# Layer 1's queries, the last exponentials and columns, and the router's input in halves; 16 rows of the first two weights loaded first

## The diff under test

Layer 1's transposed layer-norm output is transposed into two banks, copied, projected and rounded (high and low part) in two halves of 128 tokens. The exponentials of the last two heads are made first for the columns of key half 0 of both heads, then for those of key half 1, and the weighting of the last four heads waits for each separately. The bias matmuls of the output projection stand behind that weighting, and a run of warming matmuls there is gone. The last four heads' sums (`pvs[:, 1]`) are evacuated, transposed and divided in halves of the tokens, with one reciprocal for each half. The router's and first expert's input (`x3h`, `x3T`) is evacuated in halves. Some counts of warming matmuls are lower. At the start ScalarE's queue issues 16 rows of the query weights and 16 of the key weights of layer 0 ahead of the constants; the other 112 rows follow at the places where the whole loads were.

```diff
@@ -51,7 +51,7 @@
         "first": (0, 10), "top": ((2, 2, 1), (2, 3, 1)), "tail": (2, 0),
-        "on": (4, 4), "onT": 3, "left": 3, "k1": 4, "k1_rows": 2, "chain": 4, "chain2": 4, "ffn": 4, "sum": 5, "stats": 4, "root": 4, "norm": 4,
+        "on": (3, 3), "onT": 2, "left": 3, "k1": 4, "k1_rows": 2, "chain": 4, "chain2": 4, "ffn": 4, "sum": 5, "stats": 4, "root": 4, "normed": 2, "norm": 2,
         "qproj": 3, "x3": 2}
...
@@ -185,10 +185,12 @@
         Z = (bank(7, 0, 128), bank(6, 0, 128))
-        WTURN = (4, 6)
+        WTURN = ((bank(4, 0, 128), bank(4, 128, 256)), (bank(6, 0, 128), bank(0, 0, 128)))
         KBANK = {0: (3, 4, 5, 6), 1: (0, 1, 6, 7)}
         QBANK = (7, 2, 0, 1)
-        QUERIES = (bank(1, S, 2 * S), bank(4, 0, S))
+        QUERIES = ((bank(1, S, 2 * S),), (bank(4, 0, 128), bank(5, 0, 128)))
+        LNT = {"lnx": (bank(1, 0, 128), bank(1, 128, S)), "lny": (bank(1, 0, 128), bank(6, 0, 128)), "lnz": (bank(7, 0, 128), bank(5, 0, 128))}
...
@@ -242,11 +244,11 @@
             for name, dst, src in (
-                    ("x_in", xin[:], x), ("ctx_in", cin[:], ctx_in), ("q0_in", wqo[0][:, 0:512], qo0[:, 0:512]), ("ffn_w_in", wfr[:], w_ffn)):
+                    ("x_in", xin[:], x), ("ctx_in", cin[:], ctx_in), ("q0_in", wqo[0][16:, 0:512], qo0[16:, 0:512]), ("ffn_w_in", wfr[:], w_ffn)):
                 sp.dma_start(dst, src).then_inc(s[name], 16)
-            sp.wait_ge(s["k0_in"], 16)
-            sp.wait_ge(s["q0_in"], 16)
+            sp.wait_ge(s["k0_in"], 32)
+            sp.wait_ge(s["q0_in"], 32)
             for name, dst, src in (("v0_in", wkv[0][:, 512:], kv0[:, 512:]), ("v0_in", bv_row[:], late_in[:, 0:128]),
...
@@ -394,6 +396,8 @@
                     pe.wait_ge(s[f"exp{l}_sb"], 4 * t + 4)
+                elif t == NT - 1:
+                    pe.wait_ge(s[f"exp{l}_sb"], H + 2)
...
@@ -440,39 +444,35 @@
                 turn_weighted(l, 0)
+                weigh(l, 3, 0)
+                weigh(l, 3, 1)
...
                 for qt in range(2):
-                    pe.wait_ge(s[f"exp{l}_sb"], 14 + qt)
                     pe.matmul(Y[qt], ones[:], bias_row("bo", l), start=True, stop=False)
-                weigh(l, 3, 0)
-                weigh(l, 3, 1)
-                keep_warm(WARM["on"][l], 5)
                 turn_weighted(l, 1)
...
-                pe.wait_ge(s[f"pvs{l}_" + ("dve", "act")[tp]], 1)
                 for qt in range(2):
-                    last = pe.transpose(bank(WTURN[tp], qt * 128, qt * 128 + 128), pvs[:, tp, qt * 128:qt * 128 + 128], ident)
-                last.then_inc(s[f"pvT{l}_ps"], 1)
+                    pe.wait_ge(s[f"pvs{l}_" + ("dve", "act")[tp]], 1 + tp * qt)
+                    pe.transpose(WTURN[tp][qt], pvs[:, tp, qt * 128:qt * 128 + 128], ident).then_inc(s[f"pvT{l}_ps"], 1)
             def project(l):
-                keep_warm(WARM["on"][l], 0)
+                keep_warm(WARM["on"][l], 7)
                 for qt in range(2):
...
                     pe.transpose(ONT[qt], on[:, qt], ident).then_inc(s[f"onT{l}_ps"], 1)
-                keep_warm(WARM["onT"], 0)
+                keep_warm(WARM["onT"], 7)
                 pe.wait_ge(s[("o0_in", "qo1_in")[l]], 16)
...
-            def turn_normed(name, n):
+            def turn_normed(name):
                 for qt in range(2):
                     pe.wait_ge(s[f"{name}_sb"], qt + 1)
-                    last = pe.transpose(bank(n, qt * 128, qt * 128 + 128), xn[name][:, qt], ident)
-                last.then_inc(s[f"{name}T_ps"], 1)
+                    pe.transpose(LNT[name][qt], xn[name][:, qt], ident).then_inc(s[f"{name}T_ps"], 1)
...
@@ -482,8 +482,10 @@
                 pe.wait_ge(s[f"q{l}_dense"], 1)
-                pe.wait_ge(s[("lnx", "lny")[l] + "T_sb"], 1)
-                pe.matmul(QUERIES[l], dense["q", l][:], xnT[l][:], start=True, stop=True).then_inc(s[f"q{l}_ps"], 1)
+                n = len(QUERIES[l])
+                for part, dst in enumerate(QUERIES[l]):
+                    pe.wait_ge(s[("lnx", "lny")[l] + "T_sb"], part + 1)
+                    pe.matmul(dst, dense["q", l][:], xnT[l][:, part * S // n:(part + 1) * S // n], start=True, stop=True).then_inc(s[f"q{l}_ps"], 1)
...
@@ -507,14 +509,14 @@
-                pe.wait_ge(s["x3h_sb"], 1)
+                pe.wait_ge(s["x3h_sb"], 2)
                 pe.wait_ge(s["w1h_sb"], 8)
...
                 pe.wait_ge(s["router_w_in"], 16)
-                pe.wait_ge(s["x3T_sb"], 1)
+                pe.wait_ge(s["x3T_sb"], 2)
                 for qt in range(2):
...
@@ -674,18 +676,18 @@
             pe.wait_ge(s["lny_rstd"], 1)
-            keep_warm(WARM["stats"])
-            turn_normed("lny", 1)
+            keep_warm(WARM["normed"])
+            turn_normed("lny")
             keep_warm(WARM["norm"])
...
             keep_warm(WARM["qproj"], 2, 1)
-            pe.wait_ge(s["q1_hi"], 1)
+            pe.wait_ge(s["q1_hi"], 2)
             rows_settled()
...
                 spread("q", "hi", 1, t)
-            pe.wait_ge(s["q1_lo"], 1)
+            pe.wait_ge(s["q1_lo"], 2)
             spread_low(1, range(NT))
...
@@ -701,8 +703,8 @@
             pe.wait_ge(s["lnz_rstd"], 1)
-            keep_warm(WARM["stats"], 0)
-            turn_normed("lnz", 7)
+            keep_warm(WARM["normed"], 0)
+            turn_normed("lnz")
             keep_warm(WARM["x3"], 0)
...
@@ -743,12 +745,15 @@
-                act.wait_ge(s[f"{kind}{l}_ps"], 1)
-                act.activation(high[kind][:], src, ACT.Identity, bias=biasf[:, KIND[kind, l]:KIND[kind, l] + 1]).then_inc(s[f"{kind}{l}_hi"], 1)
+                n = len(src)
+                for part in range(n):
+                    act.wait_ge(s[f"{kind}{l}_ps"], part + 1)
+                    act.activation(high[kind][:, part * S // n:(part + 1) * S // n], src[part], ACT.Identity,
+                                   bias=biasf[:, KIND[kind, l]:KIND[kind, l] + 1]).then_inc(s[f"{kind}{l}_hi"], 1)
...
-                copy(dense[kind, 0][:].rearrange("p (t i d) -> p t i d", t=NT, i=4), features(w), wait, 16, f"{kind}0_dense")
+                copy(dense[kind, 0][:].rearrange("p (t i d) -> p t i d", t=NT, i=4), features(w), wait, 32, f"{kind}0_dense")
...
@@ -789,6 +794,15 @@
+            def last_exponentials(l):
+                for kt in range(2):
+                    a, z = columns_of(l, kt)
+                    for m in (H - 2, H - 1):
+                        act.wait_ge(s[f"kscores{l}_ps"], m + 1)
+                        act.activation(P[:, 1, m % 4, a:z], bank(key_bank(m), a, z), ACT.Exp, scale=SCALE).then_inc(s[f"exp{l}_sb"], 1)
...
@@ -810,14 +824,17 @@
                     topped(l, 6)
-                    exponentials(l, range(10, H))
+                    exponentials(l, range(10, H - 2))
+                    last_exponentials(l)
                     w1_high((0, 1))
...
                     topped(l, 6)
-                    exponentials(l, range(9, H))
+                    exponentials(l, range(9, H - 2))
+                    last_exponentials(l)
                     split_high(w2h, w2raw, 3, "w2_in", "w2h_sb")
-                copy(pvs[:, 1], WV[1], f"weighed{l}_ps", 4, f"pvs{l}_act")
+                for qt in range(2):
+                    copy(half(pvs[:, 1], qt), half(WV[1], qt), f"weighed{l}_ps", 4, f"pvs{l}_act")
                 if l == 0:
...
@@ -841,7 +858,9 @@
-            for name, dst, src in (("cst_in", cst[:], cst_in), ("rows_in", rows_raw[:], rows_in), ("k0_in", wkv[0][:, 0:512], kv0[:, 0:512])):
+            for name, dst, src in (("q0_in", wqo[0][0:16, 0:512], qo0[0:16, 0:512]), ("k0_in", wkv[0][0:16, 0:512], kv0[0:16, 0:512]),
+                                   ("cst_in", cst[:], cst_in), ("rows_in", rows_raw[:], rows_in), ("k0_in", wkv[0][16:, 0:512], kv0[16:, 0:512])):
                 act.dma_start(dst, src).then_inc(s[name], 16)
...
@@ -849,10 +868,10 @@
             copy(biasf[:], bank(0, S, S + 4), "biasf_ps", 1, "biasf_sb")
-            copy(xnT[0][:], bank(1, 0, S), "lnxT_ps", 1, "lnxT_sb")
+            copy(xnT[0][:], bank(1, 0, S), "lnxT_ps", 2, "lnxT_sb")
             compact("k", wkv[0], "k0_in")
             act.wait_ge(s["biasf_sb"], 1)
-            high_part("k", 0, bank(0, 0, S))
+            high_part("k", 0, (bank(0, 0, S),))
             high_part("q", 0, QUERIES[0])
...
@@ -875,7 +894,8 @@
             root("lny")
-            copy(xnT[1][:], bank(1, 0, S), "lnyT_ps", 1, "lnyT_sb")
+            for qt in range(2):
+                copy(half(xnT[1], qt), LNT["lny"][qt], "lnyT_ps", qt + 1, "lnyT_sb")
             high_part("q", 1, QUERIES[1])
...
@@ -883,8 +903,10 @@
             root("lnz")
-            copy(x3h[:], bank(7, 0, S), "lnzT_ps", 1, "x3h_sb")
-            copy(x3T[:], bank(7, 0, S), "lnzT_ps", 1, "x3T_sb")
+            for qt in range(2):
+                copy(half(x3h, qt), LNT["lnz"][qt], "lnzT_ps", qt + 1, "x3h_sb")
+            for qt in range(2):
+                copy(half(x3T, qt), LNT["lnz"][qt], "lnzT_ps", qt + 1, "x3T_sb")
```

(33 more changed lines are left out.)

## The computation

```
x = x + tanh(g_xattn[0]) * attention0(layernorm(x), ctx)      # 16 heads of 8, segment mask, softmax, output projection
x = x + tanh(g_ffn[0])   * fp6_linear(layernorm(x))           # blocks of 32 rounded to an fp6 grid
x = x + tanh(g_xattn[1]) * attention1(layernorm(x), ctx)      # 16 heads of 8, bias on keys, padding mask
x = x + tanh(g_ffn[1])   * moe(layernorm(x))                  # router, top 2 of 8 experts of width 512, layernorm

def cross_attention(tgt, mem, ...):                           # layer 1; layer 0 is alike
    q = tgt @ Wq_w.T + Wq_b
    k, v = split(mem @ Wkv_w.T + Wkv_b)
    scores = einsum('bthd,bshd->bhts', q, k * scale) + attn_bias + pad
    ctx = einsum('bhts,bshd->bthd', softmax(scores), v)
    return ctx @ out_w.T + out_b
```

## Baseline

| | |
|---|---|
| time, median of 3 runs | 99.96 us (99.79 to 100.19) |
| the profiled execution's own time | 100.08 us |
| its span on the slowest core | 98.3 us (cores 97.2 to 98.3) |
| TensorE matmul busy, weight load busy | 91.1 us (93%), 76.2 us (77%) |
| VectorE, ScalarE, GpSimd busy | 65.6 us, 64.5 us, 45.6 us |
| TensorE work on the chain that ended last | 88% |
| of it the warming matmuls of L270 | 21.7% |
| mean granted TensorE clock of the cores | 0.993 to 1.000 of full speed |

### Its profile

One profiled execution on the slowest core, in us unless ns is written; L12 is line 12 of the kernel. 1 busy time (PEld: TensorE's weight loads), 2 busy tenths in 40 slices (PEclk: granted clock), 3 DMA queues, 4 the chain that ended last, 5 costly groups with the idle time before them and its releaser, 6 DMA issues.

```text
span 98.3 us, 2262 instructions; the slowest of 8 cores (97.2 to 98.3 us)
## 1 busy us (share of the span) xinstructions
PE 91.1 (93%) x819; PEld 76.2 (77%) x819; DVE 65.6 (67%) x185; ACT 64.5 (66%) x152; POOL 45.6 (46%) x67
## 2 busy tenths in 40 slices
PE   5999999999999999988989999999999999999930
PEld 5989778766687989867855646888899999999920
DVE  1583389976224993428996622274999799999781
ACT  1514524977696976367598987448996977779410
POOL 7798800079100209299999983502440522243000
PEclk9999999999999999999999999999999999999999
DMA  1952999999960000000000000000000000000001
GB/s 46 167 173 50 134 280 280 265 342 357 288 260 33 0 7 0 0 3 0 0 0 7 0 0 0 0 7 0 0 0 0 0 10 0 0 3 0 0 0 53
DMA packets 2471, 6.79 MB, mean 69 GB/s; under 512 B 407, under 2 KB 1560, under 8 KB 2204
## 3 DMA queue, kind: packets, MB, share of 16 engines
q1 hardware_dynamic: 2020, 6.19, 22.9%
q10 hardware_dynamic: 440, 0.46, 2.0%
HBM read 6.52 MB, written 0.13 MB: 68 GB/s over the span
## 4 chain that ended last, share of the span: by engine, by line
PE 88%; ACT 4%; DVE 3%; issue 1%; DVEq 0%
PE B L270 22%; PE B L493 12%; PE B L402 8%; PE B L303 5%; PE B L539 5%; PE B L541 4%; PE B L540 4%; PE B L389 3%; ACT P L801 3%; PE B L314 3%; PE B L288 3%; PE B L387 2%; PE B L321 1%; PE B L457 1%; PE B L469 1%
## 5 line engine op out<-in xcount | busy, mean ns | idle before, releaser
L270 PE MATMUL B<-zeros 128*128 128x256 f32 x149 | 28.5, 324 | 1.2 <-DVE zeros L1101 1.2
L270 PEld LDWEIGHTS B<-zeros 128*128 128x128 f32 x149 | 22.4, 211 | 3.4 <-DVE zeros L1101 1.2
L801 ACT ACTIVATE P<-B 128x320 f32<-128x320 f32 (+1 forms) x32 | 14.9, 516 | 2.6 <-PE B L321 2.1
L834 ACT ACTIVATE P<-B,late 128x256 f32<-128x256 f32 x32 | 12.8, 487 | 3.2 <-PE B L493 3.1
L1086 DVE TENSOR_TENSOR stacks_sb<-P,stacks_sb 128x512 fp32r<-128x512 f32 x16 | 12.7, 796 | 0.6
L1198 POOL TENSOR_TENSOR w1l<-w1raw,w1h 128x1024 fp32r<-128x1024 f32 x4 | 9.4, 2372 | 3.3 <-DVE xd L1042 3.3
L963 DVE TENSOR_REDUCE mxs<-B 128x4 fp32r<-128x1024 f32 x8 | 9.5, 1222 | 1.5 <-PE B L303 1.5
L1198 POOL TENSOR_TENSOR w2l<-w2raw,w2h 128x1024 fp32r<-128x1024 f32 x4 | 9.4, 2370 | 2.2 <-ACT w2h L742 2.0
L539 PE MATMUL B<-stacks_sb,w2h 128*128 128x256 f32 x32 | 9.5, 295 | 0.1
L493 PE MATMUL B<-x3h,w1h 128*128 128x256 f32 x32 | 9.0, 282 | 0.2 <-ACT x3h L742 0.2
L402 PE MATMUL B<-P,vst 128*32 128x256 f32 (+2 forms) x128 | 8.5, 349 | 0.7 <-ACT stacks_sb L791 0.7
(11 more groups left out here) (231 smaller groups left out, 204.2 us busy)
## 6 DMA issues: line engine op xcount, KB each, us to landing
w1raw<-in_w SPq DMA_DIRECT2D x1, 2048.0 KB, 11.5
w2raw<-in_w SPq DMA_DIRECT2D x1, 2048.0 KB, 19.2
late<-in_late SPq DMA_DIRECT2D x1, 472.0 KB, 13.2
wkv<-in_kv SPq DMA_DIRECT2D x1, 320.0 KB, 11.5
wqo<-in_qo SPq DMA_DIRECT2D x1, 320.0 KB, 12.1
wqo<-in_qo SPq DMA_DIRECT2D x1, 256.0 KB, 6.4
wkv<-in_kv ACTq DMA_DIRECT2D x1, 256.0 KB, 6.4
xin<-in_x SPq DMA_DIRECT2D x1, 128.0 KB, 2.5
```

The source lines that it names most:

```text
L270: pe.matmul(bank(dst, half_of * S, half_of * S + S), zeros[:, 0:128], zeros[:], start=half_of == 0, stop=True, skip_group_check=True)
L801: act.activation(P[:, t % 2, i, 0:n], bank(key_bank(m), 0, n), ACT.Exp, scale=SCALE).then_inc(s[f"exp{l}_sb"], 1)
L834: act.activation(hr[:, e % 2, f], src, ACT.Relu, bias=c("b1")[:, k:k + 1]).then_inc(s["relu_sb"], 1)
```

## Measured

New time over old: 1.027, so slower.

The kernel after takes 102.41 and 102.87 us, the kernel before 99.79 to 100.19 us: a ratio of 1.027 (95% interval 1.022 to 1.033). It was forecast at 99.0 us and is 2.7% slower. The first four experiments have no usable time of the kernel before on their chip, so they have no ratio and are compared with each other and with its 99.8 to 100.2 us on other chips.

What follows compares the result with a forecast made beforehand. It took the kernel, where changed, as a chain of latencies between ScalarE, TensorE and VectorE: 0.45 + 0.4 + 0.15 + 0.1 - 0.1 = 1.0 us saved of 99.96, so 99.0 us, 8 in 10 between 98.3 and 99.9.

Steps and rivals of the forecast that it cites:

- the term for the load at the start: Layer 0's first weight loads: earlier landing buys nothing, two added issues on ScalarE's queue can delay key weights; cost 0.1 us.
- the strongest case against it: Key weights land 0.5 us late, ScalarE's longer queue eats the halves' gain in both layers: 100.5 us; slower given 0.10.
- Queries of layer 1: Layer 1's query copy, projection and rounding in halves: second rounding ends near 42.5 instead of 43.05 us; 0.45 us saved.
- End of layer 1's attention: Last heads in halves: weighting ends about 0.4 us earlier, evacuation through projection overlap by halves; 0.4 us saved.
- one reading: Layer 1's attention end: ScalarE's 1.06 us weight split still precedes the evacuation, which barely moves; the gain comes behind it.
- End of layer 0's attention: The same halves at the end of attention in layer 0: 0.15 us saved.
- Router input: Evacuation of the router's input in halves: 0.1 us saved.

Runs made afterwards that it cites:

- The first four experiments: Change with old loads: 98.42 to 98.63 us; kernel before with split loads: 104.65, 104.78; change with constants first: 98.29, 98.61; change with 18 more warming matmuls: 101.01.

## Looking back

### Why the prediction was wrong

**Main cause: the constants.** The loads of 16 rows were put ahead of the constants on ScalarE's queue. The constants were issued at 1.64 us in place of 0.73, beside the query weights on the other queue (1.63 us), and first used at a median of 7.02 us in place of 3.65 us. They hold the identity of every transpose and the bias of the first projection, so TensorE stood idle for about 2.2 us and then began layer 0's preparation from there. The projection of layer 0's keys began at a median of 11.49 us in place of 8.42 us. With the loads as before and all the rest of the change kept, the kernel took 98.4 us; with the constants put back first and the weights still in two pieces 98.3 and 98.6 us; with the change 102.4 and 102.9 us. The order of one transfer is worth some 4.0 us. These kernels did not all run on one chip, but the one with the loads as before took 98.4 us on both chips that it ran on. In the kernel before, the same loads without the rest of the change cost about 4.8 us (104.65 against about 99.9 us, on different chips).

**The step that failed** is the term for the load at the start, put at a cost of 0.1 us. It looked at the key weights alone, took 0.1 us for two more issues on ScalarE's queue and saw the danger in these weights landing 0.5 us late; even the strongest case against it, 100.5 us, stopped there. The key weights landed a little earlier (a median of 7.6 in place of 7.9 us). The transfer that was pushed back was the constants, for which TensorE, ScalarE, VectorE and GpSimd all wait, and it was priced nowhere; it cost some 4 us. The packets of the trace show why a delay of 0.9 us became over 3 us (median start and last end of the packets in us, from the packed traces, core 5 before, core 2 after):

```
                               before          after
x and context, 1 KB packets    2.81 / 3.44     2.51 / 3.21
constants, 952 B packets       2.67 / 3.04     5.07 / 6.53
query weights, 2 KB (SyncE)    5.93 / 7.55     4.62 / 6.44
```

Before, the constants moved among the 1 KB packets of the two small inputs and were through before the first 2 KB packet of weights of this core (3.19 us). After, they moved among the 2 KB packets. The stretches of core 2 from 3 to 6 us (all five engines busy, granted clock, DMA share, GB/s), first before, then after, show a low rate as well:

```profile
3.00:4.00 1.00, 1.00 (x7) 1.00 (x6) 0.18 (x1) 0.46 (x2) 0.81 (x2) 1.00 1.20 191
4.00:5.00 1.00, 1.00 (x9) 1.00 (x9) 0.96 (x6) 0.31 (x2) 0.13 (x1) 1.00 0.66 72
5.00:6.00 1.00, 1.00 (x17) 0.81 (x15) 0.65 (x5) 0.12 (x1) 0.94 (x4) 1.00 0.74 222
```

```profile
3.00:4.00 1.00, 1.00 (x7) 1.00 (x6) 0.48 (x3) 0.93 (x1) 0.80 (x2) 1.00 1.15 110
4.00:5.00 1.00, 1.00 (x6) 0.87 (x5) 0.39 (x4) 0.35 (x1) 0.42 (x1) 1.00 0.61 111
5.00:6.00 1.00, 0.17 (x1) 0.00 (x0) 0.00 (x0) 0.00 (x0) 0.30 (x1) 1.00 0.83 222
```

On this core the rate falls to 72 GB/s between 4 and 5 us before, and to 110 and 111 GB/s from 3 to 5 us after; it is 222 GB/s in the next. Over the eight cores it varies: from 4 to 5 us it is 43 to 167 GB/s before and 82 to 232 after, and from 3 to 4 us 145 to 216 before and 58 to 122 after. So the constants were through ahead of the dip before, and after, most of their packets moved in it or behind it. The Trainium skill, DMA: Bandwidth & Descriptors, section Queues, rings and completion order, says that each DMA engine goes round-robin between the queues it has work for; the interleaved packets agree. That the later issue is enough, without the 64 KB of weights ahead, was shown apart: with only 13 KB ahead of the constants in their queue and an issue at 1.56 to 1.59 us, the kernel before took 104.1 us. How much of the delay is the sharing with the 2 KB packets and how much the dip, and why the rate falls there, is not settled.

**A second part of the loss is TensorE's clock.** On one core TensorE idled from 5 to over 7 us, and the granted clock was then 0.69 from 7 to 9 us and 0.50 (1.2 GHz) to 11 us, where the kernel before had 1.00. On the slowest core the column says 1.00, but six warming matmuls took 1.65 us and the keys' projection 0.85 us of the chain, against 0.56 us before; there the durations tell it, and the column shows 1.00 because the packed trace has no clock record of that core before 13.7 us. By these records two of the eight cores reached the upper level (2.4 GHz) only at 13.6 and 13.7 us, three at 10.7 to 10.8 us, and three had it from 4.3 to 4.6 us on and lost it behind the gap; before, all eight had it from 4.2 to 7.0 us on and kept it through this stage. The two late cores have the longest spans, 100.6 and 101.1 us against 99.1 to 99.8 us. With 18 more warming matmuls ahead of the wait for the constants, all had it by 7.1 us and kept it to 11 us and beyond, the way from the landing to the projection fell from 4.5 to 3.5 us and the time from 102.4 to 101.0 us. So some 1.4 of the 4.0 us are the clock's (from a single run of 101.01 us) and some 2.6 us the late landing itself. The Trainium skill, TensorE: Matmul & The Clock Gate, Part 1, has the array at half its rate when it has not been kept busy; the drop behind the idle stretch on three cores and its absence when the gap is filled agree.

**What held.** The work in halves, together with the lower counts of warming matmuls, gains. It was forecast at 1.1 us, without the load's 0.1 us, and measured 1.5 us: with the loads as before the kernel took 98.39 us against 99.94 us (medians on one chip), ratio 0.985 (0.981 to 0.989). No run took the halves and the lower counts apart. The trace of that kernel has the keys' projection on one core at 8.50 us against 8.56 us before, so starts can be compared directly:

- Queries of layer 1: the statistics ahead of them start at 38.82 against 39.05 us, the first stack of queries is copied at 43.25 against 44.04 us. That is 0.56 us gained between the two, 0.45 forecast.
- End of layer 1's attention: the last heads' evacuation starts at 59.69 against 60.93 us, the statistics behind the projection at 62.81 against 64.29 us. The lead grows from 0.79 to 1.48 us: 0.69 us, 0.4 forecast. Here one reading was wrong. It said that ScalarE's weight split ahead of the evacuation holds it in place, and that the whole gain comes behind it. The row of the evacuation before said otherwise, with 0.49 us idle behind the split and TensorE's weighting as releaser. With the weighting ready earlier, the evacuation follows the split directly, so 0.45 of the 0.69 us come ahead of it and 0.24 us behind:

```profile
58.69 1.08 ACT L744 ACTIVATE w2h<-w2raw 128x1024 fp32r<-128x1024 f32 x1
...
59.69 0.45 ACT L744 ACTIVATE pvs<-B 128x128 f32<-128x128 f32 x2
```

- End of layer 0's attention: the residual sum starts at 30.88 against 31.31 us, but part of the lead is lost on the way: at the statistics of layer 1's norm it is 0.23 us, or 0.17 us once the 0.06 us of the start is taken off; 0.15 forecast.
- Router input: the lead grows by about 0.1 us, as forecast (1.48 us at the statistics, 1.53 us at `x3l`, 1.58 us at the end).

The 16 rows themselves bought nothing: with the constants first, the kernel with the split weights (98.29, 98.61 us) and the one with whole loads (98.39 to 98.63 us) take the same.

### What to carry to other kernels

When an issue is put ahead in a queue, list every transfer behind it and who waits for each; the one to price is the one with the most waiters, not the one that the change is about. A small transfer that everything needs goes out ahead of the large ones on every queue: here 0.9 us of issue time lost cost over 3 us of landing. And on a chain of handovers, read the bracket of a row: idle time with a releaser tells that the engine's own work ahead of it is not what holds it.

### What the runs showed of the hardware that was not expected

- The same 119 KB took 2.6 to 3.6 us from issue to landing before, issued at 0.73 us, and 4.9 to 5.8 us after, issued at 1.63 to 1.64 us. With only 13 KB ahead in its queue and an issue at 1.56 to 1.59 us it took 5.0 to 5.4 us on six cores, and 4.3 and 3.3 us on the other two.
- In the stretches of core 2 after from 3 to 5 us the granted clock is shown as 1.00, while a warming matmul takes 0.235 us (the row below); a later one in the chain of the kernel before, on core 5 at 8.35 us, takes 0.12 us:

```profile
1.18 3.99 PE L272 MATMUL B<-zeros 128*128 128x256 f32 x17 [1.18 <-DVE zeros L1127]
```

The column shows 1.00 wherever the trace has no clock record, so at the start the durations have to tell the speed.
